# Second attention's output gate: tanh form with two VectorE instructions, residual sum on GpSimd

## Chip, cores and metric

One core of a Trainium2 chip runs one program that holds a whole two-layer network. The metric is the device time of one execution in microseconds (us). A core has five engines, each with its own instruction queue: TensorE (PE; PEld is its weight load, which runs beside the matmul before it), VectorE (DVE), ScalarE (ACT), GpSimd (POOL), and SyncE (SP), which only issues DMAs here. An engine works through its queue in order; between engines there are only semaphores.

## The reference, cut to what matters

```python
    xn = _layernorm(x, axis=-1)
    s = _L1_attn_ref(xn, L1_attn_W_qkv, L1_attn_W_out)
    g = _silu(_L1_ffn_ref(xn, L1_ffn_Wr, L1_ffn_We))
    x = x + s * g
    return x
```

This is the second layer; the first has the same form. `x` has 4096 rows of 256 values. `s` is a windowed attention of 16 heads (windows of 128 rows, each looking at itself and the one before), multiplied by an output matrix. The gate `g` is silu(y) = y / (1 + exp(-y)) of y, a mixture of eight experts. The change concerns the last two of these lines, the gate and the sum.

## The kernel before

The program runs in stages. The last one, `stage_windows`, does the second attention, its experts and its gate, and is the only one touched. It goes over 32 tiles of 128 rows (tile t, t = 0 to 31). Per tile there are eight pairs of heads. The order of the work is one list of steps, `window_steps`, that every engine walks through, doing those parts of each step that are its own:

- ("S", p): scores of pair p. PE does six matmuls into `pss` (L1685), DVE takes the row maximum with the mask added (L1880, twice, once per head), ACT the exponential and row sums (L1794, twice) into `probs`. PE's S of pair p waits until the exponential of pair p-2 has been taken (`exp_ready`), as `pss` has two buffers.
- ("N", p): DVE forms 1/row sum (L1888), POOL multiplies `probs` by it (L1624).
- ("W", n), n = 0 to 5: a sixth of the next tile's queries, keys and values, six matmuls of 512 columns (L1647), taken out of `psw` by ACT (L1751).
- ("E", n): a quarter of the experts, six matmuls (L1647 too); DVE sums them into `y` (L1903, L1905).
- ("T", p), ("PV", p): probabilities turned, and multiplied by the values (L1705, L1726).
- ("QR", n), ("KR", n), ("R", n): the next tile's rotary embedding on DVE and on POOL, and its transposes; DVE's last part of R is L1861.
- ("X",): the next but one tile's input is split into a high part on ACT and a low part on POOL (L1585).
- ("G",) and ("OUT",), the last two steps of a tile: the gate, and the output.

A tile begins with S0, W0, S1, W1, S2, W2 on PE, so S2 is the first step of a tile that waits for an exponential of that same tile. The last tile, t = 31, has no W, QR, KR, R and X steps: there S0, S1, S2 stand directly one behind the other.

G and OUT before the change, by engine: ACT takes exp(-y) into `sig` (L1825). DVE adds 1 (L1918), takes the reciprocal (L1919) and multiplies by `y` (L1920); each of the three waits for the one ahead of it. PE multiplies the attention's output by the output matrix into `psy` (L1735, sixteen matmuls). DVE then multiplies `psy` by `sig` into `res` (L1925) and adds the residual `x1` (L1929), which releases `out_ready`; SP stores `res` on that (L1575). On every engine the next tile's S0 stands behind all of this in the queue, on DVE its row maximum L1880.

`out_ready` is also waited for by the next tile's E0 on DVE, its G on ACT and its OUT on PE, and by ACT's load of `x1` two tiles on.

Of the kernel before, what the change touches and what calls it, by code (L numbers as in the profile page):

```python
# [1465 lines left out]
def stage_windows(nc, io, keep, dram, out):  # L1466
# [6 lines left out]
    with ExitStack() as ctx:  # L1473
# [38 lines left out]
                                                    st.sem("p_ready"))  # L1512
        pv_done, ot_ready, y_ready, out_ready = st.sem("pv_done"), st.sem("ot_ready"), st.sem("y_ready"), st.sem("out_ready")
        q_rotated, k_rotated = st.sem("q_rotated"), st.sem("k_rotated")
        sig_ready, res_step = st.sem("sig_ready"), st.sem("res_step")
        stored = [st.sem(f"stored{u}") for u in range(2)]
        dve_step, pool_step = st.sem("dve_step"), st.sem("pool_step")
        keys_cleared = st.sem("keys_cleared")
# [60 lines left out]
        @block.gpsimd  # L1579
        def _(pool):  # L1580
            ch = Chain(pool, pool_step)
            def low_rows(tile, u):

                pool.wait_ge(x_high, tile + 1)
                pool.tensor_tensor(xr[1][:, u, :, :], xnt[:, u, :, :], xr[0][:, u, :, :].bitcast(F32), ALU.subtract  # L1585
                                   ).then_inc(x_ready, 1)

            def rotate(n, t, taken, table, landed):

                if n == 0:  # L1590

                    pool.wait_ge(rope_landed[table], landed)
                    wait(pool, work_taken["act"], taken)
                    wait(pool, t_ready, turns.filled(t))
                    wait(pool, k_rotated, t + 1)
                ins = rotary(pool, 1, n, table)
                if n < 5:
                    ch.link(ins)
                else:
                    ins.then_inc(k_rotated, 1)  # L1600

            low_rows(0, 0)

            ch.link(pool.memset(masks[:, :, :, :], 0.0))
            ch.link(pool.affine_select(out=masks[:, :, 1, :], in_=masks[:, :, 1, :], compare_op=ALU.is_ge, fill=FAR, base=0,
                                       pattern=[[0, 2], [-1, P]], channel_multiplier=1))
            ch.link(pool.affine_select(out=masks[:, 1, 0, :], in_=masks[:, 1, 0, :], compare_op=ALU.is_ge, fill=FAR, base=0,
                                       pattern=[[1, P]], channel_multiplier=-1))
            ch.link(pool.memset(masks[:, 0, 0, :], FAR))

            pool.memset(v[2][:, :], 0.0).then_inc(pool_set, 1)

            low_rows(1, 1)
            pool.wait_ge(pool_set, 1)
            for n in range(6):
                rotate(n, -1, 4, 0, 16)
            start = ch.k
            for t, u, i, order in tiles(pool):
                ch.base, ch.k = start + t * 5, 0
                for s in order:  # L1620
                    if s[0] == "N":
                        p = s[1]
                        wait(pool, inv_ready, PAIRS * t + p + 1)
                        pool.tensor_tensor(probs[:, p % 4, :, :], probs[:, p % 4, :, :],  # L1624
                                           inv[:, :, p:p + 1].to_broadcast([P, 2, 2 * P]), ALU.mult).then_inc(p_ready, 1)
                    elif s[0] == "KR":
                        rotate(s[1], t, work.emptied("act", t) + 4, 1 - u, 16 * (i + 1 + u))
                    elif s[0] == "X":
                        low_rows(t + 2, u)

        @block.tensor
        def _(pe):
# [39 lines left out]
            for t, u, i, order in tiles(pe):  # L1672
                w = r = 0
                for s in order:
                    if s[0] == "S":
                        p = s[1]
                        if p == 0:

                            for who in ("act", "dve"):
                                wait(pe, turn_taken[who], turns.emptied(who, t))  # L1680
                        wait(pe, exp_ready, PAIRS * t + max(p - 1, 0))
                        for role, keys in enumerate((kd[1 - u], kd[u])):
                            scores = pss[p % 2][:, :, role * P:(role + 1) * P]
                            for a, b in PARTS:
                                ins = pe.matmul(scores, qt[a][:, p, :], keys[b][:, p, :, :], start=(a, b) == PARTS[0],  # L1685
                                                stop=(a, b) == PARTS[-1])
                        ins.then_inc(s_ready, 1)
                    elif s[0] == "W":
                        bank_free(work, work_taken, order, t, w)
                        if s[1] == 0:  # L1690

                            pe.wait_ge(x_ready, t + 2)
                        project(s[1], w % 2, 1 - u)
                        w += 1
                    elif s[0] == "E":
                        bank_free(work, work_taken, order, t, w)
                        widths(w % 2, u, lambda r, k: we[r][:, k, 2 * s[1]:2 * s[1] + 2, :]).then_inc(work_ready, 1)
                        w += 1
                    elif s[0] == "T":
                        p = s[1]  # L1700
                        wait(pe, p_ready, PAIRS * t + p + 1)
                        bank_free(turns, turn_taken, order, t, r)
                        for e in range(2):
                            for role in range(2):
                                ins = pe.transpose(pst[r % 2][:, 2 * e + role, :], probs[:, p % 4, e, role * P:(role + 1) * P],  # L1705
                                                   keep["identity"][:, :])
                        ins.then_inc(t_ready, 1)
                        r += 1
                    elif s[0] == "R":
                        bank_free(turns, turn_taken, order, t, r)  # L1710
                        turn(s[1], r % 2, t + 1)
                        r += 1
                    elif s[0] == "PV":
                        p = s[1]
                        n = turns.index(order, ("T", p))
                        who = emptier(("T", p))
                        wait(pe, turn_taken[who], turns.emptied(who, t) + turns.within(order, n + 1, who))
                        if p == 0:
                            pe.wait_ge(work_taken["act"], work.emptied("act", t))
                            wait(pe, ot_ready, 2 * t)  # L1720
                        if p == 4:
                            wait(pe, ot_ready, 2 * t + 1)
                        for role in range(2):
                            for e in range(2):
                                h = 2 * p + e
                                ins = pe.matmul(pso[e * DH:(e + 1) * DH, p % 4, :], v[(t + 2 + role) % 3][:, h * DH:(h + 1) * DH],  # L1726
                                                pt[:, p % 2, 2 * e + role, :], start=(role == 0), stop=(role == 1))
                        ins.then_inc(pv_done, 1)
                    elif s[0] == "OUT":
                        wait(pe, out_ready, t)  # L1730
                        for p in range(PAIRS):
                            if p % 4 == 0:

                                wait(pe, ot_ready, 2 * t + p // 4 + 1)
                            ins = pe.matmul(psy[:, :], ot[:, p, :], wout[:, p, :], start=(p == 0), stop=(p == PAIRS - 1))  # L1735
                        ins.then_inc(y_ready, 1)

        @block.scalar
        def _(act):
# [40 lines left out]
            for t, u, i, order in tiles(act):  # L1780
# [4 lines left out]
                for s in order:  # L1785
# [35 lines left out]
                    elif s[0] == "G":  # L1821

                        act.wait_ge(work_taken["dve"], work.emptied("dve", t + 1))
                        wait(act, out_ready, t)
                        act.activation(sig[:, :], y[:, :], ACT.Exp, scale=-1.0).then_inc(sig_ready, 1)  # L1825

        @block.vector
        def _(vec):
# [38 lines left out]
            for n in range(4):  # L1867
                low_turned(n, -1, n + 1, n % 2, 0)
            start = ch.k
            per_tile = 5 + 4 + 3  # L1870
            for t, u, i, order in tiles(vec):
                ch.base, ch.k = start + t * per_tile, 0
                w = r = 0
                for s in order:
# [40 lines left out]
                        r += 1  # L1915
                    elif s[0] == "G":
                        vec.wait_ge(sig_ready, t + 1)
                        ch.link(vec.tensor_scalar(sig[:, :], sig[:, :], 1.0, None, ALU.add))  # L1918
                        ch.link(vec.reciprocal(sig[:, :], sig[:, :]))  # L1919
                        ch.link(vec.tensor_tensor(sig[:, :], sig[:, :], y[:, :], ALU.mult))  # L1920
                    elif s[0] == "OUT":
                        wait(vec, y_ready, t + 1)

                        wait(vec, stored[u], 16 * i)
                        ins = vec.tensor_tensor(res[:, u, :], psy[:, :], sig[:, :], ALU.mult)  # L1925
                        ins.then_inc(res_step, 1)
                        vec.wait_ge(res_step, t + 1)
                        vec.wait_ge(x1_landed[u], 16 * (i + 1))
                        vec.tensor_tensor(res[:, u, :], res[:, u, :], x1[:, u, :], ALU.add).then_inc(out_ready, 1)  # L1929


def make_program(nc, io, out, upto=7):
# [90 lines left out]
```

## Time and profile before

| | us |
|---|---|
| three runs | 2607.92, 2608.66, 2612.39 |
| median | 2608.66 |
| the profiled execution | 2610.79 |
| its span (first to last instruction) | 2608.8 |
| busy in the span: PE, DVE, ACT, POOL | 2386.8, 1811.7, 1434.5, 920.1 |
| one tile of `stage_windows` | 34.80 |

The profile is one execution taken by the hardware profiler. The timeline lists instructions in order of time: start, length, engine, line, operation, output<-input, count, and in square brackets how long the engine had been idle before it and who ended that. Neighbouring instructions of one line are merged, and where one number stands for a merged group it is the whole group's length. Ends of matmuls are modelled, so a PE that is busy throughout can still be waiting; distances between the starts of PE's groups tell more than their lengths. The clock column is the share of full speed that TensorE was granted.

### The profile page before, as it was taken

How to read it: one execution, taken by the hardware profiler on the slowest of the kernel's cores; microseconds unless marked ns; L12 is line 12 of the kernel's file. 1: busy time of each engine (PE TensorE's matmuls, PEld its weight loads, DVE VectorE, ACT ScalarE, POOL GpSimd, SP SyncE). 2: the span in 40 equal slices, each digit the busy share in tenths (PEclk: the TensorE clock that was granted, in tenths of full speed). 3: DMA queues.
4: the chain of work that ended last, by engine and by line, in shares of the span. 5: the costliest groups of instructions: out<-in, count | busy, mean ns of one | idle time of the engine just before them, and what ended most of it. 6: DMA issues, size and time to landing. Idle time of an engine off the chain costs nothing. (4 is left out here: it accounts for less than half of the span.)

```text
span 2608.8 us, 43446 instructions
## 1 busy us (share of the span) xinstructions
PE 2386.8 (91%) x15396; PEld 1532.5 (59%) x15396; DVE 1811.7 (69%) x4322; ACT 1434.5 (55%) x2872; POOL 920.1 (35%) x906
## 2 busy tenths in 40 slices
PE   5769999999999999969968499999999999999998
PEld 4622333333333333258867388888888888888887
DVE  7768888887878787334437567776677677666776
ACT  3515556665656565755624255555555555555555
POOL 2030101111111211024415355555555555555554
PEclk9859989999999999989988699999999999999999
DMA  3772041340404040033247100000000000000000
GB/s 125 187 173 33 11 56 26 44 62 22 63 19 64 23 62 19 7 131 138 105 165 251 35 8 15 15 15 15 15 15 10 13 15 15 15 15 15 15 10 9
DMA packets 140382, 133.58 MB, mean 51 GB/s; under 512 B 50321, under 2 KB 128151, under 8 KB 140176
## 3 DMA queue, kind: packets, MB, share of 16 engines
q1 hardware_dynamic: 110992, 101.63, 17.4%
q10 hardware_dynamic: 23680, 12.59, 1.9%
q0 software_dynamic: 5504, 16.69, 1.7%
q8 instruction: 119, 1.95, 0.3%
q14 instruction: 87, 0.71, 0.1%
HBM read 84.43 MB, written 46.14 MB: 50 GB/s over the span
## 5 line engine op out<-in xcount | busy, mean ns | idle before, releaser
L905 DVE TENSOR_REDUCE a_best<-a_ring 128x1 f32<-128x512 f32 (+3 forms) x1280 | 700.4, 604 | 158.6 <-PE a_ring L711 102.8
L817 ACT ACTIVATE a_probs<-a_pss 128x1024 f32<-128x1024 f32 (+3 forms) x640 | 555.9, 895 | 425.2 <-PE a_pss L759 410.4
L1794 ACT ACTIVATE w_probs<-w_pss,w_top 128x256 f32<-128x256 f32 x512 | 238.2, 472 | 353.9 <-DVE w_top L1880 200.4
L1624 POOL TENSOR_TENSOR w_probs<-w_probs,w_inv 128x512 f32<-128x512 f32 x256 | 300.1, 1172 | 363.5 <-DVE w_inv L1888 358.5
L670 POOL TENSOR_SCALAR_AFFINE_SELECT a_probs<-a_probs 128x256 f32<-128x256 f32 x256 | 102.5, 406 | 798.1 <-ACT a_probs L817 796.3
L1647 PE MATMUL w_psw<-wqkv,w_xr 128*128 128x512 f32 x1152 | 299.6, 396 | 11.6 <-POOL w_xr L1585 11.6
L1880 DVE CUSTOM_DVE_ANT_0 w_pss<-w_pss,w_masks 128x256 f32<-128x256 f32 x512 | 206.5, 449 | 133.1 <-PE w_pss L1685 133.0
L711 PE MATMUL a_ring<-g_kb,g_qa 96*128 96x512 bf16 (+3 forms) x640 | 231.2, 375 | 52.5 <-PEq L223 32.0
L1685 PE MATMUL w_pss<-w_kd,w_qt 128*128 128x256 f32 x1536 | 246.8, 297 | 7.1 <-ACT w_probs L1794 3.4
L711 PE MATMUL a_ring<-a_kb,a_qa 96*128 96x512 bf16 (+3 forms) x640 | 220.8, 354 | 18.9 <-DVE a_best L905 14.4
L1647 PEld LDWEIGHTS w_psw<-wqkv,w_xr 128*128 128x128 f32 x1152 | 206.0, 190 | 46.3 <-POOL w_xr L1585 12.1
L1685 PEld LDWEIGHTS w_pss<-w_kd,w_qt 128*128 128x128 f32 x1536 | 206.2, 190 | 44.2 <-issue 20.2
L759 PE MATMUL a_pss<-g_qa,g_kb 99*128 99x512 bf16 (+3 forms) x640 | 219.6, 356 | 4.5 <-ACT a_probs L817 2.0
L759 PE MATMUL a_pss<-a_qa,a_kb 99*128 99x512 bf16 (+3 forms) x640 | 209.9, 355 | 1.9 <-ACT a_probs L817 1.5
L1647 PE MATMUL w_psw<-we,w_xr 128*128 128x512 f32 x768 | 204.7, 401 | 0.0
L1806 ACT COPY w_pt<-w_pst 128x512 f32<-128x512 f32 x256 | 150.7, 589 | 95.3 <-PE w_pst L1705 95.3
L1726 PE MATMUL w_pso<-w_pt,w_v 128*64 128x128 f32 x2048 | 168.3, 285 | 0.2
L1705 PE MATMUL w_pst<-identity,w_probs 128*128 128x128 f32 x1024 | 155.4, 274 | 0.0
L778 PE MATMUL a_acc<-a_probs,a_vg 128*32 128x512 f32 (+3 forms) x1280 | 153.1, 551 | 0.8 <-POOL a_probs L670 0.7
L778 PE MATMUL a_acc<-a_probs,g_vg 128*32 128x512 f32 (+3 forms) x1280 | 152.6, 549 | 0.0
L759 PEld LDWEIGHTS a_pss<-g_qa,g_kb 99*128 99x128 bf16 x640 | 61.3, 99 | 152.8 <-ACT a_probs L817 96.0
L759 PEld LDWEIGHTS a_pss<-a_qa,a_kb 99*128 99x128 bf16 x640 | 57.8, 98 | 155.8 <-ACT a_probs L817 104.1
(223 smaller groups left out, 3987.9 us busy)
## 6 DMA issues: line engine op xcount, KB each, us to landing
e_w<-in_w SPq DMA_DIRECT2D x16, 1024.0 KB, 7.9
qk_parts<-p_parts SPq DMA_DIRECT2D x32, 384.0 KB, 3.9
g_kb<-qk_parts SPq DMA_DIRECT2D x24, 256.0 KB, 9.3
g_qa<-qk_parts SPq DMA_DIRECT2D x96, 64.0 KB, 13.0
a_kb<-qk_parts SPq DMA_DIRECT2D x24, 256.0 KB, 8.7
a_qa<-qk_parts SPq DMA_DIRECT2D x96, 64.0 KB, 13.4
p_xin<-in_x SPq DMA_DIRECT2D x8, 512.0 KB, 5.3
v_rows<-p_vout SPq DMA_DIRECT2D x8, 512.0 KB, 5.3
```

Source lines behind the costliest of these rows:

```text
L711: ins = pe.matmul(bank[:, 0:keys], qa[u][0:QR, i // TC, h, (i % TC) * P:(i % TC + 1) * P], kb[u][0:QR, h, k * CH:k * CH + keys], start=Tru ...
L759: ins = pe.matmul(pss[idx % 2][:, e, lo:CH], kb[u][0:MR, h, j * P:(j + 1) * P], qa[u][0:MR, c, h, lo:CH], start=True, stop=True)
L778: ins = pe.matmul(acc[32 * h:32 * h + 32, lo:CH], vg[u][:, j, h, :], probs[:, 2 * (pv % 2) + h // 2, h % 2, lo:CH], start=(j == 0), stop=( ...
L817: act.activation(probs[:, idx % 4, :, lo:CH], pss[idx % 2][:, :, lo:CH], ACT.Exp).then_inc(exp_done, 1)
L905: vec.tensor_reduce(best[:, i // TC, h * TC + i % TC, k:k + 1], bank[:, 0:keys], X, ALU.max).then_inc(ring_taken, 1)
L1624: pool.tensor_tensor(probs[:, p % 4, :, :], probs[:, p % 4, :, :], inv[:, :, p:p + 1].to_broadcast([P, 2, 2 * P]), ALU.mult).then_inc(p_re ...
L1647: ins = pe.matmul(psw[bank][:, :], xr[a][:, src, k, :], moving(b, k), start=(m == 0), stop=(m == len(pairs) - 1))
L1685: ins = pe.matmul(scores, qt[a][:, p, :], keys[b][:, p, :, :], start=(a, b) == PARTS[0], stop=(a, b) == PARTS[-1])
L1705: ins = pe.transpose(pst[r % 2][:, 2 * e + role, :], probs[:, p % 4, e, role * P:(role + 1) * P], keep["identity"][:, :])
L1726: ins = pe.matmul(pso[e * DH:(e + 1) * DH, p % 4, :], v[(t + 2 + role) % 3][:, h * DH:(h + 1) * DH], pt[:, p % 2, 2 * e + role, :], start= ...
L1794: ins = act.activation(probs[:, p % 4, e, :], pss[p % 2][:, e, :], ACT.Exp, bias=top[:, e, p:p + 1], scale=-1.0, accum_out=rows[:, e, p:p ...
L1880: ins = vec.tensor_tensor_reduce(out=scores, in0=scores, in1=mask_of(t), scale=1.0, scalar=HIGHEST, op0=ALU.add, op1=ALU.min, accum_out=to ...
```

## The change

The gate is written as silu(y) = 0.5 * y * (1 + tanh(y/2)). ACT takes tanh(0.5 y) in place of exp(-y). DVE forms (tanh + 1) * y in one instruction, and (0.5 * psy) * that in a second, which releases a new semaphore `gated`. POOL adds the residual, behind its other steps of the tile, and releases `out_ready`. PE's next OUT waits for `gated` in place of `out_ready`.

```diff
-        sig_ready, res_step = st.sem("sig_ready"), st.sem("res_step")
+        sig_ready, gated = st.sem("sig_ready"), st.sem("gated")
...
                     elif s[0] == "X":
                         low_rows(t + 2, u)
+                    elif s[0] == "OUT":
+                        pool.wait_ge(gated, t + 1)
+                        pool.wait_ge(x1_landed[u], 16 * (i + 1))
+                        pool.tensor_tensor(res[:, u, :], res[:, u, :], x1[:, u, :], ALU.add).then_inc(out_ready, 1)
...
                     elif s[0] == "OUT":
-                        wait(pe, out_ready, t)
+                        wait(pe, gated, t)
...
-                        act.activation(sig[:, :], y[:, :], ACT.Exp, scale=-1.0).then_inc(sig_ready, 1)
+                        act.activation(sig[:, :], y[:, :], ACT.Tanh, scale=0.5).then_inc(sig_ready, 1)
...
-            per_tile = 5 + 4 + 3
+            per_tile = 5 + 4 + 1
...
                     elif s[0] == "G":
                         vec.wait_ge(sig_ready, t + 1)
-                        ch.link(vec.tensor_scalar(sig[:, :], sig[:, :], 1.0, None, ALU.add))
-                        ch.link(vec.reciprocal(sig[:, :], sig[:, :]))
-                        ch.link(vec.tensor_tensor(sig[:, :], sig[:, :], y[:, :], ALU.mult))
+
+                        ch.link(vec.scalar_tensor_tensor(out=sig[:, :], in0=sig[:, :], scalar=1.0, in1=y[:, :],
+                                                         op0=ALU.add, op1=ALU.mult))
                     elif s[0] == "OUT":
                         wait(vec, y_ready, t + 1)
 
                         wait(vec, stored[u], 16 * i)
-                        ins = vec.tensor_tensor(res[:, u, :], psy[:, :], sig[:, :], ALU.mult)
-                        ins.then_inc(res_step, 1)
-                        vec.wait_ge(res_step, t + 1)
-                        vec.wait_ge(x1_landed[u], 16 * (i + 1))
-                        vec.tensor_tensor(res[:, u, :], res[:, u, :], x1[:, u, :], ALU.add).then_inc(out_ready, 1)
+                        vec.scalar_tensor_tensor(out=res[:, u, :], in0=psy[:, :], scalar=0.5, in1=sig[:, :],
+                                                 op0=ALU.mult, op1=ALU.mult).then_inc(gated, 1)
```

The change moves instructions at one place of a tile, its end. DVE's queue there before the change, from R's last part over G and OUT to the next tile's S0 (ISA is the masked row maximum; its second row reads out the maximum):

```order
L1861 TENSOR_TENSOR w_kd_1<-w_pst,w_kd_0 64x4x128
L1918 TENSOR_SCALAR w_sig<-w_sig 128x256 [waits w_sig_ready]
L1919 RECIPROCAL w_sig<-w_sig 128x256 [waits w_dve_step]
L1920 TENSOR_TENSOR w_sig<-w_sig,w_y 128x256 [waits w_dve_step]
L1925 TENSOR_TENSOR w_res<-w_psy,w_sig 128x256 [waits w_y_ready,w_dve_step]
L1929 TENSOR_TENSOR w_res<-w_res,w_x 128x256 [waits w_x1_landed0,w_res_step]
L1880 ISA w_pss,w_top<-w_pss,w_masks 128x256 [waits w_s_ready]
```

and with it (the line numbers behind L1630 are four higher):

```order
L1865 TENSOR_TENSOR w_kd_1<-w_pst,w_kd_0 64x4x128
L1923 SCALAR_TENSOR_TENSOR w_sig<-w_sig,w_y 128x256 [waits w_sig_ready]
L1929 SCALAR_TENSOR_TENSOR w_res<-w_psy,w_sig 128x256 [waits w_y_ready,w_dve_step]
L1884 ISA w_pss,w_top<-w_pss,w_masks 128x256 [waits w_s_ready]
L1884 ISA w_top 128x1
```

Five instructions stood between R and the next tile's row maximum, and two stand there now. POOL's queue with the change, from the end of one tile into the next (N of the last pair, X, OUT, then N of the first four pairs):

```order
L1549 TENSOR_TENSOR w_rot<-w_rot,w_crossed 128x512 [waits w_pool_step]
L1624 TENSOR_TENSOR w_probs<-w_probs,w_inv 128x512 [waits w_inv_ready]
L1585 TENSOR_TENSOR w_xr<-w_xnt,w_xr 128x256 [waits w_x_high]
L1633 TENSOR_TENSOR w_res<-w_res,w_x 128x256 [waits w_x1_landed0,w_gated]
L1624 TENSOR_TENSOR w_probs<-w_probs,w_inv 128x512 [waits w_inv_ready] x4
```

The row L1633 is the new one; the others stand as they stood. ACT's queue at the same place, with the change, from the last copy of the attention's output to the next tile's first exponential:

```order
L1824 COPY w_ot<-w_pso 128x512 [waits w_pv_done]
L1829 ACTIVATE w_sig<-w_y 128x256 [waits w_work_taken_dve]
L1787 DMA w_x<-x 128x256
L1798 ACTIVATE w_probs,w_rows<-w_pss,w_top 128x256 [waits w_t_ready,w_top_ready,w_inv_ready]
L1798 ACTIVATE w_probs,w_rows<-w_pss,w_top 128x256
```

These rows are the same as before but for their line numbers, and ACT loads a function table four times in the whole program, as before, none of them in this stage.

## Rows read from the trace of the kernel before

**Rows 1.** Stretches: us, then busy time (count) of each engine, TensorE's clock, DMA
```profile
core 0: us, PE busy (x) PEld busy (x) DVE busy (x) ACT busy (x) POOL busy (x), PEclk, DMA share, GB/s
...
1496.00:1504.00 8.00, 7.88 (x34) 6.94 (x35) 2.34 (x12) 3.12 (x10) 1.04 (x1) 0.69 0.01 2
...
1530.00:1981.60 451.60, 451.48 (x3066) 364.78 (x3064) 316.43 (x845) 260.77 (x727) 245.63 (x194) 1.00 0.05 14
```
**Rows 2.** Waits of TensorE's weight loads, 1530 to 2570: us, times, longest
```profile
PEld w_pss L1685 <- ACT w_probs L1794: 13.1, 30, 0.4
```
**Rows 3.** Timeline from the end of tile 13 into tile 14
```profile
1981.61 3.85 PE L1735 MATMUL w_psy<-wout,w_ot 128*128 128x256 f32 x16
...
1983.31 0.42 ACT L1825 ACTIVATE w_sig<-w_y 128x256 f32<-128x256 f32 x1
...
1984.26 0.29 DVE L1918 TENSOR_SCALAR w_sig<-w_sig 128x256 f32<-128x256 f32 x1
1984.58 1.75 DVE L1919 RECIPROCAL w_sig<-w_sig 128x256 f32<-128x256 f32 x1
...
1985.11 1.06 PE L1685 MATMUL w_pss<-w_kd,w_qt 128*128 128x256 f32 x6
...
1986.83 0.42 DVE L1925 TENSOR_TENSOR w_res<-w_psy,w_sig 128x256 f32<-128x256 f32 x1
...
1987.29 0.42 DVE L1929 TENSOR_TENSOR w_res<-w_res,w_x 128x256 f32<-128x256 f32 x1
...
1987.63 0.42 DVE L1880 CUSTOM_DVE_ANT_0 w_pss<-w_pss,w_masks 128x256 f32<-128x256 f32 x1
...
1988.09 1.55 PE L1647 MATMUL w_psw<-wqkv,w_xr 128*128 128x512 f32 x6
...
1989.40 0.20 ACT L1794 ACTIVATION_READ_ACCUMULATOR w_probs<-w_pss,w_top 128x1 f32 x1
...
1989.65 0.98 PE L1685 MATMUL w_pss<-w_kd,w_qt 128*128 128x256 f32 x6
...
1989.95 1.04 POOL L1624 TENSOR_TENSOR w_probs<-w_probs,w_inv 128x512 f32<-128x512 f32 x1 [7.54 <-DVE w_inv L1888]
...
1990.47 1.55 PE L1647 MATMUL w_psw<-wqkv,w_xr 128*128 128x512 f32 x6
```
**Rows 4.** Timeline, the start of tile 0, with no gate ahead of it
```profile
1497.54 2.76 PE L1647 MATMUL w_psw<-wqkv,w_xr 128*128 128x512 f32 x6
...
1501.17 1.55 PE L1647 MATMUL w_psw<-wqkv,w_xr 128*128 128x512 f32 x6
1502.56 0.88 PE L1685 MATMUL w_pss<-w_kd,w_qt 128*128 128x256 f32 x6
1503.27 1.55 PE L1647 MATMUL w_psw<-wqkv,w_xr 128*128 128x512 f32 x6
```
**Rows 5.** Timeline, the start of the last tile
```profile
2576.58 1.77 PE L1685 MATMUL w_pss<-w_kd,w_qt 128*128 128x256 f32 x12
...
2579.10 0.42 DVE L1880 CUSTOM_DVE_ANT_0 w_pss<-w_pss,w_masks 128x256 f32<-128x256 f32 x1
...
2581.12 1.89 PE L1685 MATMUL w_pss<-w_kd,w_qt 128*128 128x256 f32 x12 [2.76 <-ACT w_probs L1794]
```
**Rows 6.** Timeline, the end of the program
```profile
2601.90 3.72 PE L1735 MATMUL w_psy<-wout,w_ot 128*128 128x256 f32 x16
...
2605.72 0.42 DVE L1925 TENSOR_TENSOR w_res<-w_psy,w_sig 128x256 f32<-128x256 f32 x1 [0.15 <-PE w_psy L1735]
2606.18 0.43 DVE L1929 TENSOR_TENSOR w_res<-w_res,w_x 128x256 f32<-128x256 f32 x1
```
**Rows 7.** Single lines, 1490 to the end: count, ns shortest/median/longest, first and last start
```profile
L1905 DVE SCALAR_TENSOR_TENSOR w_y<-w_psw,coef,w_y x224: 474/484/486, 1516.7 to 2600.1; 128x256 f32<-128x256 f32 x112
...
L1585 POOL TENSOR_TENSOR w_xr<-w_xnt,w_xr x30: 726/726/727, 1529.3 to 2538.5; 128x256 fp32r<-128x256 f32 x30
...
L1624 POOL TENSOR_TENSOR w_probs<-w_probs,w_inv x256: 1041/1046/1556, 1502.3 to 2595.2; 128x512 f32<-128x512 f32 x128
...
L1880 DVE CUSTOM_DVE_ANT_0 w_pss<-w_pss,w_masks x512: 417/462/468, 1497.8 to 2593.0; 128x256 f32<-128x256 f32 x171
```

## The prediction

> **What bounds the kernel now.** I read the table of stretches first, to see which engine fills the last stage. In the 451.60 us from the end of tile 0 PE is busy for 451.48, at a granted clock of 1.00, the 2.4 GHz level; DVE is busy for 316 and ACT for 261 [rows 1]. So VectorE time as such buys nothing: DVE has over a quarter of each tile free, and taking work from it helps only where PE waits for it. Ends of matmuls are modelled, so "busy" may hide a wait, and I looked next at the waits of the weight loads, which have ends of their own. There, in tiles 1 to 30, the loads of S wait 30 times for ACT's exponential, 13.1 us in all, 0.44 us each: once per tile [rows 2].
>
> The timeline of a tile's start shows which one. The gate's chain on DVE starts at 1984.26, its reciprocal alone takes 1.75, and its last instruction starts at 1987.29; the next tile's row maximum of S0 stands behind it and starts at 1987.63. ACT reads out the sum of S0's exponential from 1989.40 for 0.20, and S2 starts on PE at 1989.65, that is 0.05 behind its end [rows 3]. What this costs is read from the starts of PE's groups. From W1 to W2 (W1's six matmuls and S2's six) it is 1990.47 - 1988.09 = 2.38 us here [rows 3]. In tile 0, which has the same steps but no gate ahead of it, it is 1503.27 - 1501.17 = 2.10 [rows 4]. The gate's chain thus costs PE **0.28 us per tile**. Part of that is that S2 starts late (1.56 behind W1's start, against 1.39 in tile 0), the other part that its first weights were not loaded ahead.
>
> The last tile has no W steps between S0, S1 and S2, so there the same chain is bare: PE waits 2.76 us for the exponential [rows 5].
>
> **The change part by part.**
>
> *The four instructions become two (DVE).* Before, from 1984.26: addition, reciprocal, multiplication, then psy times sig at 1986.83 and the residual at 1987.29, ending 1987.71 [rows 3]. After: the first new instruction has two operands and 256 columns. The nearest rows are the same kind of instruction with one operand in PSUM, 0.48 us, and the plain two-operand one, 0.42 [rows 7, 3]. I take 0.48, so it ends at 1984.74. The second needs psy. PE's sixteen matmuls start at 1981.61 and end at 1985.46 by their row [rows 3]; at the end of the program DVE starts 0.10 behind such an end (2605.72 against 2601.90 + 3.72) [rows 6]. That gives 1985.56, plus 0.48 and 0.04 to the next: DVE is free at 1986.08. S0's scores end at 1985.11 + 1.06 = 1986.17, and DVE is 0.04 behind, as it is between its own instructions: the row maximum starts at **1986.21 in place of 1987.63, 1.42 earlier**, set by PE itself and no longer by the gate. From there to S2's possible start it is 1989.65 - 1987.63 = 2.02, so S2 could start at 1988.23. Without a wait it would start at 1988.09 + 1.39 = 1989.48, its weights a little ahead of that. The slack is about 1 us, so the whole wait goes.
>
> Gain in tiles 1 to 30: 30 x 0.28 = **8.4 us**. The bounds: 30 x 0.17 = 5.1 if only the late start is won (1.56 - 1.39), and 30 x 0.44 = 13.1 if all the waiting of the weight loads were PE time. I take 0.28, since it is read with and without a gate in one trace.
>
> *The last tile.* The same 1.42 there: S0 and S1 end at 2576.58 + 1.77 = 2578.35, so S0 ends one set of six earlier (0.71, from 1502.56 to 1503.27 [rows 4]), at 2577.64, and the row maximum can start at 2577.68 in place of 2579.10 [rows 5]. S2 moves with it, its 2.76 us of waiting shrinks to 1.34, and everything behind it in this tile hangs on it: **1.4 us**. What is late next is still the exponential of S0, now behind PE's own scores.
>
> *The residual sum on POOL.* In a tile it costs nothing: POOL has nothing to do from X until N of pair 0, 7.54 us idle until 1989.95 [rows 3]. The new addition waits for `gated` at about 1986.04 and is the only thing queued ahead of N0. That N0 comes earlier itself (its exponential ended at 1989.60 and would now end at 1988.18), but even a late end of the addition at 1987.1 leaves a microsecond. PE's OUT, DVE's E0, ACT's G and the load of x1 wait for `out_ready` or `gated` of a tile before, at least a third of a tile old; SP's store is released at some 1986.8, ahead of the 1987.71 of before. At the program's very end it is bare: 256 columns with two operands in SBUF take 0.73 on POOL in X against 0.43 for DVE's addition [rows 7, 6]. That is +0.30, with +0.06 for the heavier multiplication ahead of it and 0.01 for the hand-over (0.05 from ACT to PE above, 0.04 on DVE). **+0.4 us**; bounds +0.1 (as fast as DVE) and +0.7 (1.04, POOL's time for 512 columns) [rows 7].
>
> For that sum the Trainium skill speaks against the change: GPSIMD Engine Reference, section 4.1 "Engine selection", sends an elementwise addition to VectorE, and section 3.1 gives 1.96 times VectorE's time for it. The row of X over that of DVE's addition makes 1.7 times. By the page the addition would be an estimated 0.84 and the sum 0.1 us worse. The rule is about one instruction; here the engine that it would spare is the idle one.
>
> *Does POOL's addition hold up the row maximum?* The two would run side by side, POOL from about 1986.1 to 1986.8. If DVE had to stand still for it, the row maximum would start at 1986.85, 0.65 later: the tiles have the slack, the last tile would lose 0.65. The row maximum took 417 to 468 ns in all 512 of its runs, while POOL's N stretched from 1041 to 1556 [rows 7], so I charge nothing and keep 0.65 as a bound. The Trainium skill, SBUF — State Buffer, section "SBUF: two separate sides", has VectorE and GpSimd lock each other out of a shared port pair for a whole instruction, where VectorE's has two inputs in SBUF or runs in a two-port mode. By that rule the row maximum, with one input in PSUM, would not wait, which is what its row shows.
>
> *Tanh for the exponential (ACT).* The activation ends at 1983.73 and DVE comes to it at 1984.26 [rows 3], so it has 0.5 us of cover, more than its own 0.42. The built program loads no table in this stage, so I charge nothing. If it were longer than that cover, DVE's first instruction would be late, but that one has 0.8 us until psy is there.
>
> **The sum.** -8.4 - 1.4 + 0.4 = **-9.4 us**. Against the profiled execution's 2610.79 (span 2608.8 and 2.0 around it) that is 2601.4. The median of the three runs lies 2.1 lower, at 2608.66, so the forecast for a median is **2599.2**.
>
> **The rivals.**
>
> *Another wait takes the place at once.* PE shows as busy for all but 0.12 of 451.6 us, so freeing S2 may only show the next thing at the same place, such as W2's bank, which ACT empties right behind S0's exponential. Then only the last tile's 1.4 less 0.4 remains: 2607.7, no measurable change. Against it: in tile 0 W2 starts 2.10 behind W1 with the same banks and the same engines, and ACT's emptying moves forward with the exponential.
>
> *Slower: TensorE's clock.* The change makes PE denser. If that cost it its 2.4 GHz level now and then, the gain would be eaten: six matmuls of W take 2.76 at the stage's start, where the granted clock of the stretch is 0.69, against 1.55 at 1.00 [rows 4, 1], so each microsecond on the lower side loses 0.44. From 9.4 / 0.44 = 21 us of such clock, 2% of the stage, the kernel is no faster; with 43 us it is 9.5 slower, 2618. Against it: the clock is 1.00 through 451 us in which PE is already shown as full, and the low stretch stands at the start, where PE had waited for its inputs.
>
> *The change doing something else than it says* can be left out: the queues show two instructions on DVE, one on POOL, and ACT's as it was.
>
> **How the numbers follow.** Forecast 0.82, the other wait 0.13, the clock 0.03, and 0.02 for half the gain (2604). A measurement of this kernel can tell 0.2%, 5.2 us, from no change. The forecast lies beyond that even at its worse bounds (5.1 + 0.8 - 0.7 = 5.2, just there). So: faster 0.82, same 0.15, slower 0.03. The range: 2604 is half the gain and just beyond those worse bounds; downward 2597 is some 0.35 per tile, as the bound of 0.44 counts waiting that PE covers with work it had; both also leave a microsecond for the spread of the runs shown (2607.92 to 2612.39).
>
> **What would show it.** After the change a tile should take 34.52 us in place of 34.80; W1 to W2 should take 2.10; the waits of weight loads for the exponential should go in tiles 1 to 30 and PE's wait in the last tile shrink to 1.3; the row maximum of S0 should start some 0.04 behind PE's scores. The new sum on POOL should take 0.7 and be followed by idle time. The forecast is wrong if W1 to W2 stays near 2.4, if a wait of the same size appears elsewhere in the tile, or if the clock column falls below 1.00.

## The result, and the profile after

The changed kernel takes 2599.58 us (median of six runs, 2596.16 to 2605.86) against 2609.30 for the kernel before in the same comparison (six runs, 2607.92 to 2612.58): a ratio of 0.9961, 95% interval 0.9949 to 0.9974, 9.7 us less. The forecast was 2599.2.

The profiled execution is itself the slowest of its six, 2605.86. It reached the last stage later than the profiled run of before: tile 0's output matmuls start at 1533.51 in place of 1529.21. Nothing ahead of there was changed, nor in the kernels e1 to e6 below; over these eight profiled executions that start lies anywhere from 1527.45 to 1533.55. So stages are compared here from that start on: to the end of the span it was 1079.6 us before and is 1070.4 now, 9.2 less.

The waits of the weight loads in the changed kernel, 1530 to 2570, to be laid beside [rows 2] (us in all, times, longest):

```profile
PEld w_psy L1739 <- ACT w_ot L1824: 7.8, 30, 0.3
...
PEld w_pss L1689 <- ACT w_probs L1798: 0.2, 1, 0.2
```

The 13.1 us and 30 times of S waiting for the exponential are down to 0.2 and one. The other row stood there before too; it comes back below.

The timeline of the changed kernel at the same place as [rows 3], the end of tile 13 into tile 14:

```profile
1982.37 3.85 PE L1739 MATMUL w_psy<-wout,w_ot 128*128 128x256 f32 x16
...
1985.01 0.43 DVE L1923 SCALAR_TENSOR_TENSOR w_sig<-w_sig,w_y 128x256 f32<-128x256 f32 x1
...
1985.87 1.06 PE L1689 MATMUL w_pss<-w_kd,w_qt 128*128 128x256 f32 x6
1986.32 0.42 DVE L1929 SCALAR_TENSOR_TENSOR w_res<-w_psy,w_sig 128x256 f32<-128x256 f32 x1 [0.88 <-DVE w_sig L1923]
...
1986.82 0.74 POOL L1633 TENSOR_TENSOR w_res<-w_res,w_x 128x256 f32<-128x256 f32 x1 [3.66 <-DVE w_res L1929]
1986.96 0.43 DVE L1884 CUSTOM_DVE_ANT_0 w_pss<-w_pss,w_masks 128x256 f32<-128x256 f32 x1 [0.22 <-PE w_pss L1689]
...
1988.74 0.20 ACT L1798 ACTIVATION_READ_ACCUMULATOR w_probs<-w_pss,w_top 128x1 f32 x1
...
1988.85 1.55 PE L1651 MATMUL w_psw<-wqkv,w_xr 128*128 128x512 f32 x6
...
1990.03 1.04 POOL L1624 TENSOR_TENSOR w_probs<-w_probs,w_inv 128x512 f32<-128x512 f32 x1 [2.47 <-DVE w_inv L1892]
1990.24 0.88 PE L1689 MATMUL w_pss<-w_kd,w_qt 128*128 128x256 f32 x6
...
1990.95 1.55 PE L1651 MATMUL w_psw<-wqkv,w_xr 128*128 128x512 f32 x6
```

The row maximum now waits for PE's scores (0.22), not behind the gate. It starts 1.09 us behind S0's start, where it was 2.52 before. S0's exponential is done at 1988.94, 1.3 us ahead of S2's start at 1990.24, and from W1 to W2 it is 2.10, as in tile 0. POOL's addition ends at 1987.56 and POOL is then idle for 2.47. A tile takes 34.53 us (34.52 to 34.53 in tiles 0 to 29; before 34.80 to 34.81).

The last tile, beside [rows 5], and the end of the program, beside [rows 6], in the changed kernel's timeline:

```profile
2572.71 1.78 PE L1689 MATMUL w_pss<-w_kd,w_qt 128*128 128x256 f32 x12
...
2573.81 0.43 DVE L1884 CUSTOM_DVE_ANT_0 w_pss<-w_pss,w_masks 128x256 f32<-128x256 f32 x1 [0.22 <-PE w_pss L1689]
...
2575.84 1.89 PE L1689 MATMUL w_pss<-w_kd,w_qt 128*128 128x256 f32 x12 [1.35 <-ACT w_probs L1798]
...
2596.64 3.72 PE L1739 MATMUL w_psy<-wout,w_ot 128*128 128x256 f32 x16
...
2600.46 0.42 DVE L1929 SCALAR_TENSOR_TENSOR w_res<-w_psy,w_sig 128x256 f32<-128x256 f32 x1 [2.27 <-PE w_psy L1739]
2600.97 0.72 POOL L1633 TENSOR_TENSOR w_res<-w_res,w_x 128x256 f32<-128x256 f32 x1 [10.00 <-DVE w_res L1929]
```

PE's wait in the last tile is 1.35 in place of 2.76. At the end the residual sum is done 2601.69 - 2596.64 = 5.05 us behind the start of the output matmuls, where it was 4.71.

The single lines of the changed kernel (ns shortest/median/longest):

```profile
L1829 ACT ACTIVATE w_sig<-w_y x32: 419/419/420, 1535.2 to 2597.2; 128x256 f32<-128x256 f32 x32
```
```profile
L1633 POOL TENSOR_TENSOR w_res<-w_res,w_x x32: 721/741/746, 1538.0 to 2601.0; 128x256 f32<-128x256 f32 x32
```
```profile
L1884 DVE CUSTOM_DVE_ANT_0 w_pss<-w_pss,w_masks x512: 418/433/467, 1501.9 to 2587.7; 128x256 f32<-128x256 f32 x171
```

Tanh takes what the exponential took. The row maximum, which runs beside POOL's addition, is no longer than before [rows 7], and the addition is 0.02 longer beside it than alone at the end.

### The profile page after: what moved, and what is told of

It is laid out like the page before. It is cut to its first block and busy times, and to the rows that moved or that the text cites. A ratio compares the mean times of both kernels' runs of the same rounds, so it can differ in the third digit from the quotient of the medians.

```text
span 2603.9 us, 43382 instructions
## 1 busy us (share of the span) xinstructions
PE 2383.7 (92%) x15396; PEld 1539.3 (59%) x15396; DVE 1734.4 (67%) x4226; ACT 1437.4 (55%) x2872; POOL 943.5 (36%) x938
```

## The experiments

The theory to be tested: VectorE's chain costs only as far as it makes S2 on TensorE late, so there is a threshold, with no effect on one side of it and one us per us on the other. The main rival (A): VectorE's time as such counts, in proportion. The stage's figures are all from the traces: "gap" is from the start of S0 on PE to the start of its row maximum on DVE, a tile is the mean from tile 0's output matmuls to tile 30's, "last" is from tile 30's to tile 31's, "end" from tile 31's to the end of the span.

| kernel | gap | tile | last | end | time, median | ratio to before (95%) |
|---|---|---|---|---|---|---|
| before | 2.52 | 34.80 | 28.69 | 6.89 | | |
| changed | 1.09 | 34.53 | 27.30 | 7.23 | 2599.58 | 0.9961 (0.9949 to 0.9974) |
| e1, tanh, sum on VectorE | 1.25 | 34.53 | 27.45 | 6.90 | 2599.93 | 0.9955 (0.9941 to 0.9968) |
| e2, exponential, sum on GpSimd | 2.06 | 34.53 | 28.23 | 7.22 | 2603.47 | 0.9973 (0.9963 to 0.9983) |
| e3, two idle multiplications | 1.42 | 34.53 | 27.61 | 7.85 | 2604.22 | 0.9967 (0.9954 to 0.9979) |
| e4, four | 2.05 | 34.54 | 28.24 | 8.49 | 2605.25 | 0.9976 (0.9964 to 0.9988) |
| e5, six | 2.80 | 35.08 | 30.47 | 9.25 | 2620.99 | 1.0039 (1.0024 to 1.0053) |
| e6, eight | 3.43 | 35.72 | 30.19 | 9.87 | 2643.83 | 1.0126 (1.0111 to 1.0141) |
| f1, step X later | 1.09 | 34.41 | 27.29 | 7.23 | 2597.89 | 0.9944 (0.9932 to 0.9956) |
| f2, and last tile filled | 1.09 | 34.41 | 26.15 | 7.23 | 2595.91 | 0.9937 (0.9924 to 0.9950) |

The kernel before had a median of 2611.03 beside e1 to e4 and of 2611.02 beside the last four.

**Each half of the change alone.** e1 keeps the tanh form and puts the sum back on VectorE:

```diff
                         vec.scalar_tensor_tensor(out=res[:, u, :], in0=psy[:, :], scalar=0.5, in1=sig[:, :],
                                                  op0=ALU.mult, op1=ALU.mult).then_inc(gated, 1)
+                        vec.wait_ge(gated, t + 1)
+                        vec.wait_ge(x1_landed[u], 16 * (i + 1))
+                        vec.tensor_tensor(res[:, u, :], res[:, u, :], x1[:, u, :], ALU.add).then_inc(out_ready, 1)
```

> The changed kernel with the residual sum back on VectorE behind the psy multiplication (three VectorE instructions, none on GpSimd). Queue theory (VectorE's chain costs only as far as it delays S2 on TensorE): the next row maximum comes some 0.3 us later than in the changed kernel, inside its slack of about 1.0 us, so a tile stays at 34.53 us; the last tile loses 0.3, the program's end wins 0.3: the time of the changed kernel, 9 to 10 us below before. Rival A (VectorE time as such counts, 9.7 us for the 2.4 us a tile taken off it): 80% of the gain, 7.8 us. Rival B (the sum on GpSimd is what frees VectorE): most of the gain is lost, 0 to 3 us below before.

The tile is the same 34.53; the last tile loses 0.15 and the end wins 0.33. The time is the changed kernel's. Rival B falls. The time alone, whose interval runs from some 8 to 15 us below before, hardly tells rival A's 7.8 us from 9 to 10; the tile, which lost nothing, does.

e2 keeps the exponential, the addition, the reciprocal and the multiplication, and moves only the sum:

```diff
-                        ins = vec.tensor_tensor(res[:, u, :], psy[:, :], sig[:, :], ALU.mult)
-                        ins.then_inc(res_step, 1)
-                        vec.wait_ge(res_step, t + 1)
-                        vec.wait_ge(x1_landed[u], 16 * (i + 1))
-                        vec.tensor_tensor(res[:, u, :], res[:, u, :], x1[:, u, :], ALU.add).then_inc(out_ready, 1)
+                        vec.tensor_tensor(res[:, u, :], psy[:, :], sig[:, :], ALU.mult).then_inc(gated, 1)
```

> The kernel before with the residual sum on GpSimd alone; the gate stays with the exponential, addition, reciprocal and multiplication. Queue theory: the row maximum starts 0.34 us earlier than before, which takes S2's lateness of 0.17 and nearly all of the weight loads' wait, so a tile takes 34.53 to 34.60 us (0.20 to 0.27 less than before); last tile 0.34 less, end of the program 0.34 more: 6 to 8 us below before. Rival A: 0.46 of 2.4 us taken off VectorE a tile, 1.9 us below before. Rival C (the reciprocal is what counts): no change against before.

The whole gain of a tile is there, with the 1.75 us reciprocal still in place. The timeline of e2, S0 on PE and its row maximum:

```profile
1985.94 1.06 PE L1689 MATMUL w_pss<-w_kd,w_qt 128*128 128x256 f32 x6
...
1988.01 0.42 DVE L1884 CUSTOM_DVE_ANT_0 w_pss<-w_pss,w_masks 128x256 f32<-128x256 f32 x1
```

The gap is 2.07, 0.45 less than before and not 0.34 as expected, and that is enough. Both halves thus win the tile's 0.27 us by themselves; their gains don't add. What e2 lacks is the last tile, where every part of the gap counts. Rivals A (1.9 us) and C (nothing) fall: it is 7.6 us below before, and 8.2 in the stage.

**Putting work back.** e3 and e4 are the changed kernel with two and four multiplications whose result nobody uses:

```diff
+                        for n in range(2):
+                            vec.tensor_scalar(spare[:, n, :], psy[:, :240], 0.5, None, ALU.mult)
                         vec.scalar_tensor_tensor(out=res[:, u, :], in0=psy[:, :], scalar=0.5, in1=sig[:, :],
                                                  op0=ALU.mult, op1=ALU.mult).then_inc(gated, 1)
```

> The changed kernel with two multiplications of psy into a spare tile (240 columns) put on VectorE ahead of the one that makes res. Queue theory: the row maximum comes some 0.7 us later, still inside the slack of about 1.0, so a tile stays at 34.53; the last tile takes 0.7 and the end 0.9 more: 1.6 us above the changed kernel, 7 to 9 below before. Rival A (0.9 us a tile put back of 2.4): 3.6 us of the gain lost, 6 below before.

> The same with four such multiplications. Queue theory: the row maximum comes 1.6 to 1.8 us later than in the changed kernel, 0.6 to 0.8 beyond the slack: S2 starts 0.4 to 0.6 late and loads its first weights late (0.1), so a tile takes 35.0 to 35.2 us; last tile 1.6 and end 1.8 more: 18 to 24 us above the changed kernel, 8 to 14 above before, although VectorE does less a tile than before. Rival A (1.8 us a tile put back of 2.4): 2.4 us below before.

e3 left the tile as it was, as expected, with 0.31 more in the last tile and 0.62 at the end where 0.7 and 0.9 were expected. Its time is no evidence against rival A, whose 6 us below before lies inside the interval; its tile is. e4 missed by far, 2.5 us above the changed kernel in the stage and not 18 to 24. The dose was wrong. The timeline of e4 at the end of a tile:

```profile
1981.13 1.35 DVE L1931 TENSOR_SCALAR w_spare<-w_psy 128x240 f32<-128x240 f32 x4 [0.87 <-DVE w_sig L1924]
1982.40 0.41 DVE L1932 SCALAR_TENSOR_TENSOR w_res<-w_psy,w_sig 128x256 f32<-128x256 f32 x1
1982.73 0.42 DVE L1885 CUSTOM_DVE_ANT_0 w_pss<-w_pss,w_masks 128x256 f32<-128x256 f32 x1
```

One multiplication took 0.40 us but the next started 0.32 behind its start, as neither waits for the other, so four of them delay the instruction that makes res by 1.27. Of that the row maximum sees only 0.96: in the changed kernel it starts 0.64 behind that instruction's start, as it waits for PE's scores, and here 0.33 behind it, so 0.31 us are covered there. The same 0.3 us are missing in e1 (its gap is 0.16 longer, in place of 0.46) and in e3 (0.33 in place of 0.64). So e4's gap came to 2.05 and not to 2.7. That is e2's gap, and e2's tile. A gap beyond the threshold was still to be tried: six and eight of them (from the fifth on they write the same four buffers again, behind one wait).

> The changed kernel with six multiplications of psy into a spare tile (240 columns each) on VectorE ahead of the one that makes res; in the run with four, each moved the row maximum by only 0.32 us, so that dose stayed inside the slack. Queue theory: from the start of S0 on TensorE to its row maximum it is 1.09 us in the changed kernel, 2.05 with four, 2.52 before; with six it should be 2.7 to 2.8, 0.2 to 0.3 beyond before, so a tile takes 35.0 to 35.1 us; the last tile and the end take 1.7 more each: 17 to 20 us above the changed kernel, 8 to 11 above before, with some 0.4 us less VectorE work a tile than before. Rival A (VectorE time as such): 2.0 of the 2.4 us put back, 1.6 us below before.

> The same with eight. Queue theory: 3.3 to 3.4 us from S0 to its row maximum, so a tile takes 35.6 to 35.8 us, a slope of one us per us beyond the slack; last tile and end 2.3 more each: 36 to 44 us above the changed kernel. Rival A: 2.6 us put back of 2.4, 1 us above before.

The timeline of e5, tile 13 into 14:

```profile
1986.99 1.06 PE L1690 MATMUL w_pss<-w_kd,w_qt 128*128 128x256 f32 x6
...
1989.79 0.42 DVE L1885 CUSTOM_DVE_ANT_0 w_pss<-w_pss,w_masks 128x256 f32<-128x256 f32 x1
1989.99 1.55 PE L1652 MATMUL w_psw<-wqkv,w_xr 128*128 128x512 f32 x6
...
1991.81 0.98 PE L1690 MATMUL w_pss<-w_kd,w_qt 128*128 128x256 f32 x6 [0.27 <-ACT w_probs L1799]
...
1992.63 1.55 PE L1652 MATMUL w_psw<-wqkv,w_xr 128*128 128x512 f32 x6
```

From W1 to W2 it is now 2.64. The tile's excess over 34.53 against the gap is flat and then one line: 0 at 1.09, 1.25, 1.42, 2.05 and 2.06; 0.27 at 2.52; 0.55 at 2.80; 1.19 at 3.43. Even one tile of e4 that had a gap of 2.40 by chance took 34.67, 0.14 more, and one of e6 with 3.81 took 36.08, 1.55 more. The slope is one, and the threshold 2.25 us, 1.16 beyond the changed kernel's gap. In the stage e5 is 21.7 us above the changed kernel, where 17 to 20 were expected, and e6 41.2, inside its 36 to 44; what e5 has beyond its range lies mostly in its last tile (last section).

How little VectorE's own time says is seen in the table of stretches, 1540 to 2560 (busy time of PE, PEld, DVE, ACT, POOL), for the kernel before, for e2, for e6 and for the changed kernel, in this order:

```profile
1540.00:2560.00 1020.00, 1019.69 (x6918) 824.08 (x6917) 716.46 (x1910) 589.94 (x1646) 557.76 (x442) 1.00 0.05 14
```
```profile
1540.00:2560.00 1020.00, 1020.00 (x6968) 833.05 (x6966) 713.06 (x1900) 594.97 (x1663) 584.52 (x475) 1.00 0.05 14
```
```profile
1540.00:2560.00 1020.00, 994.22 (x6749) 803.44 (x6748) 702.93 (x2004) 575.34 (x1606) 567.63 (x462) 1.00 0.05 13
```
```profile
1540.00:2560.00 1020.00, 1020.00 (x6970) 833.07 (x6968) 652.15 (x1842) 597.49 (x1661) 584.58 (x474) 1.00 0.05 14
```

VectorE is about equally busy in the first three, 70, 70 and 69%, with tiles of 34.80, 34.53 and 35.72; the changed kernel, with 64%, has e2's tile. Rival A is out.

**The same reading used again.** After the change the weight loads of the output matmuls still waited 30 times, 7.8 us, for ACT's copy of the second half of the attention's output. On ACT the split of the next input (X) stands ahead of that copy, and nobody is in a hurry for it. f1 moves it, for all engines:

```diff
-              ("PV", 6), ("X",), ("R", 3), ("PV", 7), ("G",), ("OUT",)]
+              ("PV", 6), ("R", 3), ("PV", 7), ("X",), ("G",), ("OUT",)]
```

> The changed kernel with step X (the split of the next input, 0.40 us on ScalarE, 0.73 on GpSimd) moved behind the last PV step, so that ScalarE copies the second half of the attention's output 0.4 us earlier. In the changed kernel the weight loads of the output matmuls wait 0.26 us a tile for that copy, and the sixteen matmuls take 3.78 us against 3.66 in the two tiles without X. Queue theory (a wait on TensorE goes when what stands ahead of its releaser is moved away): 34.41 us a tile, 3.6 us below the changed kernel, 13 below before. Rival D (the wait is covered by matmuls of the first half): a tile stays at 34.53.

The tile is 34.41, as expected, so rival D falls. The timeline of f1 shows the order, with the copy (L1824) now ahead of the split (L1774, and L1585 on POOL) and the sixteen matmuls in 3.72, where the changed kernel's row had 3.85:

```profile
1979.79 3.72 PE L1739 MATMUL w_psy<-wout,w_ot 128*128 128x256 f32 x16
...
1980.57 0.59 ACT L1824 COPY w_ot<-w_pso 128x512 f32<-128x512 f32 x1
...
1981.05 0.41 ACT L1774 CAST w_xr<-w_xnt 128x256 fp32r<-128x256 f32 x1
...
1981.54 0.73 POOL L1585 TENSOR_TENSOR w_xr<-w_xnt,w_xr 128x256 fp32r<-128x256 f32 x1 [6.42 <-ACT w_xr L1774]
```

f2 adds to that a filled wait in the last tile:

```diff
+    last_steps.remove(("E", 0))
+    last_steps.insert(last_steps.index(("S", 2)), ("E", 0))
```

> The former, and in the last tile the first experts step E0 (six matmuls, 1.4 us) is moved between S1 and S2, into TensorE's wait of 1.35 us for the exponential. Queue theory: that wait shrinks to under 0.2 and the last tile ends 1.2 to 1.4 us earlier: 4.9 us below the changed kernel, 14 below before. Rival E (the last tile is bound by the chain of row maximum, exponential and sums, so the filled wait comes back behind it): no change against the former.

The last tile went from 27.29 to 26.15, 1.14 us, a little less than expected: PE's wait at S2 is gone, and the next wait for an exponential went from 0.66 to 0.85. Rival E falls but for that part. In time f2 and f1 can't be told apart (their intervals overlap); f2 is 0.9937 of before, the lowest ratio of all kernels here, and 4.8 us below the changed kernel in the stage.

## Why the prediction held, step by step

- *The tiles.* Forecast 30 x 0.28 = 8.4. From tile 0's output matmuls to tile 30's it was 1044.00 us and is 1035.83: 8.17. The row maximum was placed 1.10 behind S0's start and came at 1.09. That the wait really was S2's is shown by e5 and e6, which bring it back us by us.
- *The slack.* The sum gave 1.25 us to S2's start and the text, with S2's weights a little ahead of that, spoke of about 1; the runs put it at 1.16.
- *The last tile.* Forecast 1.42, measured 1.39. PE's wait there is 1.35 (forecast 1.34).
- *The end.* Forecast +0.37, measured +0.34, out of terms that were each a little off: the multiplication of psy takes 0.42 and not 0.48, POOL's addition 0.72, and from DVE's end to POOL's start it is 0.09 and not 0.05.
- *The sum* was -9.4; the stage measures -9.2 and the times -9.7, which agree within the interval.
- *The price of 0.48 for VectorE's new instructions* was too high: 0.43 and 0.42. Also, DVE was not free 0.04 behind a length but earlier: the row maximum started 0.34 behind the start of the 0.42 us instruction ahead of it in the trace of before [rows 3], which my sum did not use. Neither mattered, as PE's scores came last.
- *What the prediction did not see* is how the gain divides. It counted the chain's shortening as one thing, 1.42 us. In a tile 0.27 of it is enough, and moving the sum (0.45) or the tanh form (1.27) wins that alone (e2, e1). Only the last tile uses all of it.
- *POOL.* The addition is hidden in every tile. The Trainium skill's ratio of 1.96 for an elementwise addition (GPSIMD Engine Reference, section 3.1, at N = 2048) stands against 741 ns on POOL to 425 on DVE before, for 256 columns here: 1.74. By the Trainium skill's rule on the shared port pair (SBUF — State Buffer, "SBUF: two separate sides") the row maximum would not wait for that addition; the row maximum's 418 to 467 ns agree.
- *The clock.* TensorE's granted clock is 1.00 through the changed kernel's tiles, with PE denser than before; that rival fell.

## What to carry to other kernels

When one engine is full, look at its weight loads' waits and at start-to-start distances, not at its busy time: a stretch that shows as 100% busy held 0.27 us of waiting in each tile, and the same step without the wait elsewhere in the trace gave its price. Then find the instruction that stands ahead of the releaser in its queue; only the part of it that goes beyond the slack is worth anything, so the cheapest cut (one addition moved to an idle engine) can win as much in the steady state as the whole change. The last round, which here has no filler work, follows another rule (every part of the gap counts) and is to be summed by itself.

## What the runs showed of the hardware that was not expected

- VectorE instructions that don't wait for one another overlap: multiplications of 240 columns out of PSUM took 0.40 us each but started 0.32 apart (e3, e4). Adding up lengths gave a delay of 1.6 to 1.8 us for four of them where it was 1.27, of which the row maximum saw 0.96.
- TensorE's full clock was lost in the last tile of e5 and of e6, and the length of PE's wait alone does not say when. Before, PE waited 2.76 us at S2 [rows 5], and the granted clock was 1.00, the 2.4 GHz level, in the wait and behind it. In e5 it waited 3.05, and the clock fell to 0.50, the 1.2 GHz level, about 2 us into that wait, and was 0.50 behind it. The timeline of e5, two stretches of the wait and one behind it, and the stretch behind the wait of the kernel before:

```profile
2583.15 1.77 PE L1690 MATMUL w_pss<-w_kd,w_qt 128*128 128x256 f32 x12
2587.97 2.93 PE L1690 MATMUL w_pss<-w_kd,w_qt 128*128 128x256 f32 x12 [3.05 <-ACT w_probs L1799]
```
```profile
2586.00:2587.00 1.00, 0.00 (x0) 0.00 (x0) 1.00 (x6) 0.10 (x1) 0.72 (x1) 0.98 0.00 0
2587.00:2588.00 1.00, 0.03 (x1) 0.03 (x1) 0.57 (x4) 1.00 (x5) 0.00 (x0) 0.50 0.27 93
```
```profile
2588.00:2591.00 3.00, 3.00 (x14) 3.00 (x15) 1.12 (x7) 1.26 (x6) 1.41 (x2) 0.50 0.05 15
```
```profile
2581.00:2584.00 3.00, 2.33 (x16) 1.96 (x16) 1.94 (x10) 1.93 (x10) 1.93 (x2) 1.00 0.01 3
```

The same twelve matmuls took 2.93 us there in place of 1.89. That is 1.0 of the 1.5 us by which e5's last tile is longer than expected (3.2 above the changed kernel's, and not 1.7). In e6 PE waited 3.68, longer still, and the clock was 1.00 to the end of that wait; it fell just behind it, and the twelve took 2.56:

```profile
2609.00:2610.00 1.00, 0.00 (x0) 0.00 (x0) 0.69 (x4) 0.98 (x5) 0.00 (x0) 1.00 0.15 50
2610.00:2611.00 1.00, 0.91 (x7) 0.78 (x7) 0.17 (x1) 0.95 (x5) 0.62 (x1) 0.94 0.27 89
2611.00:2612.00 1.00, 1.00 (x5) 1.00 (x5) 0.86 (x5) 0.00 (x0) 0.43 (x1) 0.50 0.00 0
```

What decides when the clock falls stays open here: each of these is one execution.
